# A vision tower with a quantised FFN on one core: another order for the last step and the end

### Which function is being tuned?

```
h = concat(class_token, patches @ W_lin.T + b_lin) + position_embeddings
n = layernorm(h)                                   # per token
K = exp(n @ Wk);  S = cumsum(K * (n @ Wv)) / (cumsum(K) + 1e-6)
h = h + (S * sigmoid(n @ Wq)) @ Wc
u = bit_linear(layernorm(h), w1)                   # 256 -> 1024 channels
u = silu(conv1d(u, conv_w, conv_b))                # per channel, 3 taps along the tokens
h = h + bit_linear(u, w2)                          # 1024 -> 256 channels
# bit_linear: x is scaled by 127 / max|x| of its token, rounded and scaled back;
#             w is scaled by 1 / mean|w|, rounded to -1, 0, 1 and scaled back
```

### What does the change do?

Step 3, on TensorE: the query projection follows the value projection directly, and the transposes of group 1 to tokens come behind the token transposes of group 2; the attention output comes ahead of the hidden transposes of group 2; the down projection of group 1 is moved into the end. On ScalarE the SiLU of group 1 comes behind the query's tanh and the token copies. On VectorE the maxima of group 1 come behind the attention's running mean, and the convolution of group 2 behind the attention's residual and moments.

In the end, the first two channel groups of group 3's convolution come ahead of group 2's transposes to tokens, the maxima of group 2 come behind them, and the other two behind the maxima. The hidden values of group 2 are rounded by GpSimd and not by ScalarE. In steps 1 and 2 VectorE adds the embeddings one place earlier each, and the last part of the convolution comes behind the moments of the attention's residual. The list `ring` follows. The arithmetic is the same. The diff, with unchanged lines cut:

```diff
         up, down, nxt = f >= 0, e >= 0, g + 1 < G
-        use = [("v", g)] + ([("yT", e, j) for j in range(NT[e])] if down else []) + [("q", g)]
-        use += [("emb01", g + 1)] * (nxt and g > 0) + [("xqT", f)] * up + [("w2T",)] * (g == 1)
+        turned = [("yT", e, j) for j in range(NT[e])] if down else []
+        use = [("v", g)] + turned * nxt + [("q", g)]
+        use += [("emb01", g + 1)] * (nxt and g > 0) + [("xqT", f)] * up + turned * (not nxt) + [("w2T",)] * (g == 1)
         use += ([("up", f, j) for j in range(NT[f])] if up else []) + [("x", 1, k) for k in range(KF)] * (g == 0)
         use += [("emb2", g + 1)] * (nxt and NT[min(g + 1, G - 1)] > 2)
+        use += (tiles("wc", g) if g == G - 1 else [])
         use += [("w1T",)] * (g == 0) + [("f1", f, i) for i in range(KH // 2 - 1)] * up
-        use += (tiles("q2_", e) if down else []) + tiles("wc", g)
-        use += [("f1", f, KH // 2 - 1)] * up + (tiles("f2_", e) if down else [])
+        use += (tiles("q2_", e) if down else []) + (tiles("wc", g) if nxt else [])
+        use += [("f1", f, KH // 2 - 1)] * up + (tiles("f2_", e) if down and nxt else [])
         return use + [("hnT", g + 1), ("k", g + 1)] * nxt
...
     ring += [u for g in range(G) for u in step_uses(g)]
-    ring += [("xqT", G - 1)] + [("up", G - 1, j) for j in range(NT[G - 1])] + [("yT", G - 2, j) for j in range(NT[G - 2])]
-    ring += [("f1", G - 1, i) for i in range(KH // 2)] + tiles("q2_", G - 2) + tiles("f2_", G - 2)
+    ring += [("xqT", G - 1)] + [("up", G - 1, j) for j in range(NT[G - 1])] + [("f2_01", G - 3)]
+    ring += [("f1", G - 1, 0), ("f1", G - 1, 1)] + [("f2_2", G - 3)] * (NT[G - 3] > 2)
+    ring += [("yT", G - 2, j) for j in range(NT[G - 2])] + [("f1", G - 1, i) for i in range(2, KH // 2)]
+    ring += tiles("q2_", G - 2) + tiles("f2_", G - 2)
     ring += [("yT", G - 1, j) for j in range(NT[G - 1])] + tiles("q2_", G - 1) + tiles("f2_", G - 1)
...
             add_residual(G - 3)
+            round_hidden(G - 2)
             add_residual(G - 2)
...
 
-            def ffn_down(f):
+            def ffn_down(f, j0=0, j1=NTM):
 
                 pe.wait_ge(w2T_ok, 1)
-                for j, (t0, n) in enumerate(TILES[f]):
+                for j, (t0, n) in list(enumerate(TILES[f]))[j0:j1]:
                     if j != 1:
...
                 project(g, "v", wv_sb, v_ps)
-                if e >= 0:
+                if e >= 0 and g < G - 1:
                     for j in range(NT[e]):
...
                     tokens_to_channels(f)
+                if g == G - 1:
+                    for j in range(NT[e]):
+                        hidden_to_tokens(e, j)
                 if 0 < g < G - 1:
...
                     embed(g + 1, 2)
+                if g == G - 1:
+                    attn_out(g)
                 if f >= 0:
...
                         rounded_to_channels(e, j)
-                attn_out(g)
+                if g < G - 1:
+                    attn_out(g)
                 if f >= 0:
                     hidden_to_channels(f, KH // 2 - 1)
-                if e >= 0:
+                if e >= 0 and g < G - 1:
                     ffn_down(e)
...
                 ffn_up(G - 1, j)
+            ffn_down(G - 3, 0, 2)
+            hidden_to_channels(G - 1, 0)
+            hidden_to_channels(G - 1, 1)
+            ffn_down(G - 3, 2)
             for j in range(NT[G - 2]):
                 hidden_to_tokens(G - 2, j)
-            for i in range(KH // 2):
+            for i in range(2, KH // 2):
                 hidden_to_channels(G - 1, i)
...
 
-            def scale_down(f):
+            def scale_down(f, j0=0, j1=NTM):
 
                 act.wait_ge(step2_ok, f + 1)
-                for j, (t0, n) in enumerate(TILES[f]):
+                for j, (t0, n) in list(enumerate(TILES[f]))[j0:j1]:
                     act.wait_ge(f2_ps, DONE[f] + j + 1)
...
                     scale_tokens(f)
-                if e >= 0:
+                if e >= 0 and g < G - 1:
                     silu(e)
...
                     collect_tokens(f)
+                if g == G - 1:
+                    silu(e)
                 if g == 1:
...
             scale_tokens(G - 1)
-            scale_down(G - 3)
             collect_tokens(G - 1)
             collect_up(G - 1, 0)
+            scale_down(G - 3, 0, 2)
+            conv_middle(G - 1, 0)
+            conv_middle(G - 1, 1)
+            scale_down(G - 3, 2)
             silu(G - 2)
-            for i in range(KH // 2):
-                conv_middle(G - 1, i)
-                if i < NT[G - 2]:
-                    round_tile(G - 2, i)
+            conv_middle(G - 1, 2)
+            conv_middle(G - 1, 3)
             for j in range(NT[G - 2]):
...
                 f, e = g - 1, g - 2
-                if f >= 0:
+                if f >= 0 and g < G - 1:
                     token_scales(f)
...
                     clip_up_weights()
-                if e >= 0:
+                if e >= 0 and g < G - 1:
                     for j in range(NT[e]):
...
                     hidden_scales(e)
+                if 0 < g < G - 1:
+                    embed_add(g + 1, 0)
                 keys_reciprocal(g, 0)
                 if 0 < g < G - 1:
-                    embed_add(g + 1, 0)
+                    embed_add(g + 1, 1)
                 keys_reciprocal(g, 1)
-                if 0 < g < G - 1:
-                    embed_add(g + 1, 1)
                 running_mean(g)
...
                     clip_down_weights()
-                if f >= 0:
-                    conv_sides(f, 0)
-                    conv_sides(f, 1)
                 if g < G - 1:
                     if f >= 0:
+                        conv_sides(f, 0)
+                        conv_sides(f, 1)
                         conv_sides(f, 2)
                     residual(g)
+                    second_moments(g)
                     if f >= 0:
                         conv_sides(f, 3)
-                    second_moments(g)
-
+                if g == G - 2:
+                    token_scales(g)
+
+            for j in range(NT[G - 3]):
+                hidden_max(G - 3, j)
+            hidden_scales(G - 3)
             residual(G - 1)
             second_moments(G - 1)
-            conv_sides(G - 2, 2)
+            conv_sides(G - 2, 0)
             token_scales(G - 1)
-            conv_sides(G - 2, 3)
+            for i in range(1, KH // 2):
+                conv_sides(G - 2, i)
             collect_up_last()
             conv_sides(G - 1, 0)
+            conv_sides(G - 1, 1)
             for j in range(NT[G - 2]):
...
             hidden_scales(G - 2)
-            for i in range(1, KH // 2):
-                conv_sides(G - 1, i)
+            conv_sides(G - 1, 2)
+            conv_sides(G - 1, 3)
             for j in range(NT[G - 1]):
```

### What did one profiled run look like?

One profiled execution on the slowest core, in us unless ns is written; L12 is line 12 of the kernel. 1 busy time (PEld: TensorE's weight loads), 2 busy tenths in 40 slices (PEclk: granted clock), 3 DMA queues, 4 the chain that ended last, 5 costly groups with the idle time before them and its releaser, 6 DMA issues. The chain is left out here.

```text
span 191.6 us, 2556 instructions
## 1 busy us (share of the span) xinstructions
PE 146.3 (76%) x894; PEld 116.7 (61%) x894; DVE 126.1 (66%) x254; ACT 100.4 (52%) x144; POOL 57.4 (30%) x76
## 2 busy tenths in 40 slices
PE   7897998965969999969994998946852893149274
PEld 5786786754746787648772878933632882139163
DVE  0173566999682991997999485779669426680622
ACT  0655311694314138755924877395780764593730
POOL 5010124933351330644093323806403310000400
PEclk9999999997888999999998599996999698556957
DMA  5999960000000000000000000110000010000011
GB/s 189 274 306 404 260 178 3 0 3 2 0 0 0 3 0 2 0 0 3 0 2 0 0 0 5 31 32 0 3 0 0 24 48 0 2 0 3 22 50 48
DMA packets 4568, 9.09 MB, mean 47 GB/s; under 512 B 910, under 2 KB 3340, under 8 KB 4428
## 3 DMA queue, kind: packets, MB, share of 16 engines
q1 hardware_dynamic: 4256, 8.70, 15.4%
q10 hardware_dynamic: 300, 0.23, 0.6%
HBM read 7.71 MB, written 1.21 MB: 47 GB/s over the span
## 5 line engine op out<-in xcount | busy, mean ns | idle before, releaser
L493 PE MATMUL pair<-linT,xT 128*111 128x256 f32 (+1 forms) x132 | 31.8, 397 | 4.0 <-ACT xT L720 3.6
L493 PEld LDWEIGHTS pair<-linT,xT 128*111 128x111 f32 (+1 forms) x132 | 23.5, 181 | 10.6 <-ACT xT L717 4.4
L757 ACT ACTIVATE y<-pair,cb_sb,cw_sb 128x333 f32<-128x333 f32 (+1 forms) x24 | 13.2, 623 | 9.4 <-PE pair L556 9.4
L545 PE MATMUL pair<-w1T,xqT 128*111 128x512 f16 (+1 forms) x44 | 12.7, 442 | 5.8 <-ACT xqT L834 3.4
L595 PE MATMUL pair<-w2T,q2T 128*111 128x256 f16 (+1 forms) x88 | 15.2, 350 | 1.3 <-ACT q2T L824 1.3
L1009 DVE SCALAR_TENSOR_TENSOR y<-pair,cw_sb,y 128x324 f32<-128x324 f32 (+1 forms) x24 | 11.9, 537 | 6.5 <-ACT y L757 3.8
L962 DVE RECIPROCAL krec<-ksum 128x333 f32<-128x333 f32 (+2 forms) x8 | 15.7, 1982 | 0.0
L556 PE MATMUL pair<-ident,up 111*128 111x111 f32 (+1 forms) x88 | 11.9, 286 | 4.8 <-DVE y L1018 3.5
L787 ACT ACTIVATE up<-pair,step 111x1024 f32<-111x1024 f32 (+1 forms) x10 | 10.7, 1113 | 9.3 <-PE pair L545 9.3
L409 POOL TENSOR_TENSOR o_sb<-o_sb,h 111x256 f32<-111x256 f32 (+1 forms) x9 | 6.3, 723 | 30.3 <-ACT o_sb L798 30.3
L595 PEld LDWEIGHTS pair<-w2T,q2T 128*111 128x111 f16 (+1 forms) x88 | 14.2, 175 | 1.7 <-issue 1.7
(11 more groups left out here) (125 smaller groups left out, 317.4 us busy)
## 6 DMA issues: line engine op xcount, KB each, us to landing
x_flat<-in_x_dram SPq DMA_DIRECT2D x6, 576.0 KB, 12.9
up<-in_L_ffn_w_dram SPq DMA_DIRECT2D x1, 1024.0 KB, 12.5
act<-in_L_ffn_w_dram SPq DMA_DIRECT2D x1, 1024.0 KB, 17.0
out_dram<-o_sb SPq DMA_DIRECT2D x10, 96.0 KB, 1.7
lin_sb<-in_L_tok_W_lin_dram SPq DMA_DIRECT2D x1, 768.0 KB, 5.0
wk_sb<-in_L_attn_Wk_dram SPq DMA_DIRECT2D x1, 256.0 KB, 10.3
wv_sb<-in_L_attn_Wv_dram SPq DMA_DIRECT2D x1, 256.0 KB, 10.4
wq_sb<-in_L_attn_Wq_dram SPq DMA_DIRECT2D x1, 256.0 KB, 10.8
```

What stands on the lines that cost most here:

```text
L493: last = nc.tensor.matmul(ps[:n, j % 2, :D], xT[:, k, FIRST[g] * L + t0:FIRST[g] * L + t0 + n], linT[:, k, :], start=(k == 0), stop=(k == ...
L545: last = nc.tensor.matmul(ps[:n, b, :], xqT(f)[:, d, t0:t0 + n], w1T[:, d, b * BANK:(b + 1) * BANK], start=(d == 0), stop=(d == KD - 1))
L757: nc.scalar.activation(y_of[f][:, k, :], pair(("f1", f, i))[:, b, :T[f]], ACT.Identity, bias=cb_sb[:, k:k + 1], scale=cw_sb[:, k, 1:2]).th ...
```

### How long did it take before?

| | |
|---|---|
| median of three runs | 194.5 us (193.25 to 196.14) |
| the profiled execution, its own time | 193.43 us |
| its span in the profile | 191.6 us |
| busy: TensorE (PE), its weight loads | 146.3 us (76%), 116.7 us |
| busy: VectorE (DVE) | 126.1 us (66%) |
| busy: ScalarE (ACT) | 100.4 us (52%) |
| busy: GpSimd (POOL) | 57.4 us (30%) |
| mean granted clock of TensorE | 0.893 |
| granted clock from 162 to 174 us | 0.50 |

### Faster or slower?

The changed kernel took 184.88 us, the median of four runs (183.73 to 187.23), against 194.08 us for the kernel before beside it: 9.2 us less. The prediction was 188.5 us with a range of 185.5 to 191.5, so the time lies 0.6 us under the range.

A forecast was written before the change was run, and what follows sets the result against it. No engine is full where the change acts; chains across engines set the end. Gains of 0.7 + 4 + 2, nearly 7 us, less 1 us for new waits, gave 188.5 us, range 185.5 to 191.5.

The forecast's parts named there:

- steps 1 and 2: Second embedding's wait of 2.44 us shrinks, while step 1's later last tap delays token scales 1.3 us; together 0.7 us gain.
- step 3 and the end: Attention residual earlier, group 3's up projection at 147 to 149, group 2's maxima ending near 161: 4 us earlier.
- the rounding: Group 2's three tiles: 3.54 us on GpSimd against 5.2 on ScalarE, down projection not awaiting the third's copy; 2 us gain.
- the discount: 1 us taken off the summed gain for new waits in the changed ring and lists.
- the tail: Group 3's own work after group 2's down projection: 15 us, left alone by the change.
- the wait for the third convolution part: In step 3, PSUM ring holds group 3's tokens until that part is done, giving back part of the 7 us.
- its way to a slower kernel: Later taps delay token scales 1.3 us each, moved down projection stretches the end 4.3 us: about 199 us; chance 0.04.

### Why was the prediction right in direction and short in size?

It expected faster, with 6.7 us of gain less 1 us for unforeseen waits; the kernel gained 9.2 us (194.08 to 184.88 us), and 184.88 lies just outside the range of 185.5 to 191.5. Between the two profiled executions 9.7 us went, 4.0 us more than the 5.7 foreseen: 1.3 us of that in steps 1 and 2 (0.7 foreseen, 2.0 measured), 0.9 us in step 3 and the end (4 and 4.9), 0.6 us in the rounding (2 and 2.6), 1.0 us by the discount and 0.2 us in the tail.

**The main cause: the last step's attention half goes ahead of the FFN's turns.** Before, VectorE took the three SiLU maxima of group 1 (3.5 us) and then the reciprocals of the running sums, so the running mean ended at 136.5 us, and the attention output stood on TensorE behind the hidden transposes. In the changed kernel the running mean ends at 128.5 us, and the residual starts at 132.3 us instead of 143.2. Made alone on the kernel before, this order cut the time between group 2's token scales and group 3's up projection from 29.5 to 26.0 us, and the kernel took 190.0 us, a ratio of 0.983 (0.975 to 0.991). Taken out of the changed kernel alone, it cost 6.2 us by the medians; but three of the four runs had a lower TensorE clock, and the fourth took 185.7 us, only 0.8 us more than the changed kernel, so what it is worth beside the rest of the change stays open between these. The prediction had the direction and the path right, and the size too small: it put the attention residual at about 136 us, group 3's up projection at 147 to 149 and the end of group 2's maxima near 161, and they came at 132.3, 145.2 and 157.9 us, some 2 us of each because step 3 began earlier. It was also right that the 11 us of the residual do not all arrive. It named the wait for the third convolution part; the trace shows TensorE waiting 3.2 us for the second, ahead of the last hidden transposes, since a PSUM pair must be emptied first, and then 1.8 us for ScalarE to scale group 3's tokens. It foresaw 4 us from this step and the new end together; by the stretches they gave 4.9 us.

**The end's order.** With the end put back alone the kernel took 185.8 us. Moving group 1's down projection behind group 3's up projection brings that up projection 3.1 us forward, and 1.5 us come back, because the up projection now runs right behind TensorE's waits, at a granted clock of 0.56, and takes 3.48 us and not 1.94. From its end to the reciprocal behind group 2's maxima 9.6 us pass with the down projection there or elsewhere. The prediction named this move as its way to a slower kernel, with the whole 4.3 us of the down projection as a loss; that time had stood on the path before as well, and at the new place it added nothing. (Its 199 us for that case also needs the 2 us of the rounding as a gain: 194.5 + 2 x 1.3 + 4.3 is 201.4. And 194.5 less its own 5.7 us is 188.8, not 188.5.)

**The rounding: the right stretch, the wrong reason.** The prediction put 2 us on GpSimd rounding in a row where ScalarE rounded between its copies. From the reciprocal to the down projection the time fell by 2.6 us (7.1 to 4.5). With ScalarE rounding behind its last convolution copies the stretch was 4.6 us and the kernel 184.8 us, no slower. What counts is that the convolution copies (0.95 us for two, and two stood behind each rounding) are done ahead of the rounding: the last of them ended within 0.1 us of the reciprocal. In the kernel before, a tile's rounding waited behind the copy although its data was ready: the Trainium skill, page PSUM — Partial Sum Buffer, section Engine vs sequencer instructions, says that the queues of ScalarE, VectorE and GpSimd are strictly first in, first out. By that rule, the trace agrees: roundings start 1.97 to 1.99 us apart, 1.24 of rounding and some 0.75 of copying that is not overlapped, and 1.17 us apart (3.50 us for three) once the copies stand ahead.

**The step that failed in size: steps 1 and 2, 0.7 us predicted and 2.0 us in the profiles.** The term of 0.7 us for both steps together was mis-sized. The order of work was read rightly: step 1 lost 0.8 us (the start of the token transposes of step 2 moved by 0.96 us, 0.15 of it from the kernel's very beginning), and the wait for the second embedding fell from 2.44 to 0.55 us. What was left out is the clock. Before, TensorE's granted clock was 0.59 from 104 to 112 us, behind that wait; in the changed kernel it was 1.00. The stretch from step 2's token transposes to group 2's token scales fell by 3.0 us (28.0 to 25.0). With the embeddings alone put back the kernel took 186.7 us (+1.8), the clock being 0.79 from 108 to 116 us. With the orders of both steps put back, three of four runs took 187.7 to 188.5 us and the fourth, at the highest clock, 184.5 us, no more than the changed kernel. But an execution with the new order and no long wait also met a clock of 0.79 there and took 1.6 us longer over that stretch than three others. So of the 3.0 us an estimated 1.1 to 1.4 belong to the order, and the rest to the clock. Less what step 1 lost, the order alone gives some 0.3 to 0.6 us, close to the 0.7 predicted: what the sum lacked is the 1.6 us of the clock. In the traces it fell in this stretch in all four executions with the old embedding order and in one of four with the new, so the new order may make it likelier to stay up, and does not assure it. The Trainium skill, page TensorE: Matmul & The Clock Gate, section What's actually happening, states of the start of a kernel that the number of matmuls at the lower clock differs from run to run. The traces here show the same in mid-kernel: the same twelve matmuls of the attention's output, in the same order of work, took 2.88 us in three executions and 4.40 us in a fourth.

**The discount.** The 1 us taken off for new waits in the changed ring and lists was not needed beside the terms as measured. New waits did come: 1.8 us ahead of group 3's token transposes, which before followed the down projection without one, and 0.6 us ahead of an embedding in step 2. But both lie inside the stretches as measured, the first in the 4.9 us of step 3 and the end, the second in the 0.8 us that step 1 lost. The 3.2 us ahead of the last hidden transposes had been 3.5 us before, and from the down projection of group 2 to the end of the span 19.1 us pass, as before (19.3).

Open: why the clock fell in one execution of the new step 2 and not in three others was not found; the runs at the highest clock with steps 1 and 2 put back (184.5 us) and with step 3 put back (185.7 us) have no trace; and the moments' order was not run by itself. Its effect is bounded by two kernels with the old embedding order and the same clock pattern: from the last convolution part's start to the end of the token scales 7.1 us pass with it and 7.4 without.

### What carries over to other kernels?

In the last steps of a software pipeline nothing follows that fills the waits, so the steady state's order need not be the best: put first what starts the last group's chain, and let the older group's work fill in. A piece moved along a chain pays only what its move does not cost elsewhere: here 3.1 us less 1.5, because TensorE's lower clock behind a wait then met the matmuls of the up projection and no longer those of the piece. Before work is moved to another engine, look at what stands between its pieces in the list of the engine that has it: a reorder there was worth as much here.

### What did the runs show of the hardware?

Rounding a tile of 111x1024 in f32 took 1.19 us on GpSimd and 1.17 to 1.24 us on ScalarE; GpSimd was no slower, and while it rounded three tiles VectorE ran eight convolution instructions on PSUM at 0.78 to 0.79 us for two, against 0.78 to 0.87 before. The same twelve attention matmuls took 2.88 us at a granted clock of 1.00 and 4.40 to 4.67 us when the clock had fallen (to a mean of 0.72 from 108 to 114 us, and of 0.55 from 112 to 116 us), the same eight matmuls of 128x512 1.93 us at 1.00 and 3.48 us at 0.56, and 24 transposes through the identity in f32 took 2.78 to 2.84 us at 1.00 and 4.50 us at a mean of 0.57: transposes too run at the granted clock. In one execution the clock fell from 1.00 to a mean of 0.77 from 108 to 112 us, though TensorE had waited no longer than 1.42 us at a time since 96 us; in three others with the same waits it stayed at 1.00.
